# Second expert choice of a two-layer kernel: from one exact top-256 sort to a threshold search by pairs of batches

## The diff under test

Batches are taken in two pairs. For a pair, affinities are copied so that 128 partitions hold 16 (batch, expert) rows eight times over, each copy testing another threshold: ten passes fix the 30 bits of the 256th largest affinity, three bits each (a count on VectorE, one small matmul, small VectorE operations). Masks, rank products, one-hot tables and list products then give the token lists. For pair 0 the first five passes stand in the attention's rounds for tiles 27 to 31, the others in its draining rounds; for pair 1 they stand between expert products of steps 2 to 5. Gates travel with the gathered rows (8 more columns of `n_rows`). Expert blocks now go through all 8 experts for pair 0, then again for pair 1, so each block loads and splits its own weights; the first block's up weights are split during attention.

```diff
-        aff = sb("aff", [P, S // P // 2, 2, B, E])
-        gval = sb("gval", [P, 2 * S // E // P, B * E])
+        aff = sb("aff", [P, B // 2, S // P, 2, E])
...
+        PE_ORDER = [("transposes_out", 5), ("turn2", 3), ("tail_a", 6), ("outputs0", 3), ("transposes_in", 0), ("scores0", 1),
+                    ("outputs1", 3), ("turn0", 2), ("outputs2", 3), ("turn1", 2), ("scores1", 0), ("tail_b", 6), ("logits", 6)]
+        ACT_ORDER = [("exps1", 2), ("probs_high0", 3), ("shares_exp", 5), ("exps0", 2), ("probs_high1", 3), ("copy_out", 5),
+                     ("high_in", 0), ("weights_high", 0), ("shares_copy", 5), ("probs_high2", 3)]
+        DVE_ORDER = [("stats_in", 0), ("normalise_out", 6), ("moments_in", 0), ("residual", 5), ("shares_max", 5), ("probs_low0", 4),
+                     ("tail_a", 7), ("stats_out", 5), ("moments_out", 5), ("largest1", 2), ("reciprocals", 3), ("probs_low1", 4),
+                     ("maxima1", 2), ("low_in", 1), ("probs_low2", 4), ("largest0", 2), ("digit", 2), ("maxima0", 2),
+                     ("shares_div", 5), ("count", 2), ("normalise_in", 0), ("tables", 0), ("weights_low", 2), ("tail_b", 7)]
...
+        def load_up(sp, j):
+            wait(sp, d_wl, FT1 * j)
+            sp.dma_start(w1u[:], a["w1"][j % E][:, 0:WU]).then_inc(d_w[0], 16)
...
+                if t == 14:
+                    load_up(sp, 1)
+                if t == 26:
+                    gates_sync(sp, 0)
...
+        def choose_pe(pe, q, p, bank0, bank1):
+            pe.wait_ge(k_dve, ready_at(q, p))
+            if p < DIGITS:
+                last = pe.matmul(bank0[:, 0:1], same[:].rearrange("p c n -> p (c n)"), passed[:], start=True, stop=True)
+            elif p == THR:
+                last = pe.transpose(bank0[:, 0:RB], thrb[0:RB, :], ident[0:RB, 0:RB])
+            elif p == RANKS:
+                rank1 = bank1[:, 0:2 * NI * RB].rearrange("p (n c) -> p n c", n=2)
+                both1 = mask2[:].rearrange("p n i c -> p n (i c)")
+                pe.matmul(rank1, tri1[:], both1, start=True, stop=False)
+                for i in range(1, NI):
+                    pe.matmul(rank1[:, :, i * RB:], ones1[:], both1[:, :, 0:(NI - i) * RB], start=False, stop=False)
+                for i in range(NI):
+                    last = pe.matmul(rank1[:, 1, :].rearrange("p (i c) -> p i c", c=RB), ones1[:],
+                                     mask2[:, 0, i, :].unsqueeze(1).to_broadcast([P, NI, RB]), start=False, stop=i == NI - 1)
+            elif p == FILL:
+                for b in range(2):
+                    for i in range(NI):
+                        cols = slice(i * RB + b * E, i * RB + b * E + E)
+                        last = pe.matmul(bank0[:, b * P:(b + 1) * P], hotA[:, cols, :].rearrange("p e a -> p (e a)"),
+                                         hotC[:, cols, :].rearrange("p e c -> p (e c)"), start=i == 0, stop=i == NI - 1)
+            else:
+                for b in range(2):
+                    last = pe.matmul(bank1[:, b * RB:(b + 1) * RB], turned[:, b].rearrange("p a c -> p (a c)"), of_eh[:],
+                                     start=True, stop=True)
+            last.then_inc(k_pe, 1)
...
+        def gates_act(act, q):
+            if q == 0:
+                act.wait_ge(k_set, SETS)
+            else:
+                act.wait_ge(k_gate, 16)
+            act.activation(affs[:], aff[:, q].rearrange("p i b e -> p b i e"), ACT.Copy, scale=thg[:, 0:1]).then_inc(k_act, 1)
+        def gates_sync(sp, q):
+            sp.wait_ge(k_act, A_GATE * (q + 1))
+            sp.dma_start(n_rows[q * 2 * S:(q + 1) * 2 * S, D:D + E].rearrange("(t p) e -> p t e", p=P),
...
+        def count(dve, ch, q, i):
...
+            at = cdig[:, 0:1] if i == 0 else cand[:]
+            ch(dve.tensor_scalar(junk[:], atr[:], at.bitcast(F32), None, ALU.is_ge, ALU.add, accum_out=cnt1[:]))
+            ch(dve.tensor_scalar(passed[:], cnt1[:], CAP - 0.5, None, ALU.is_ge))
+        def choose_dve(dve, ch, q, p, bank0, bank1):
+            dve.wait_ge(k_pe, PSTEPS * q + ROWS + p + 1)
+            one = slice(q, q + 1)
+            if p < DIGITS:
+                ch(dve.tensor_scalar(dig[:], bank0[:, 0:1], -1.0, float(8 ** (DIGITS - 1 - p)), ALU.add, ALU.mult))
+                if p + 1 < DIGITS:
+                    ch(dve.scalar_tensor_tensor(cand[:], dig[:], thr1[:, one], cdig[:, p + 1:p + 2], ALU.bitwise_or, ALU.bitwise_or))
+                ch(dve.tensor_tensor(thr1[:, one], thr1[:, one], dig[:], ALU.bitwise_or))
+                if p + 1 == DIGITS:
+                    ch(dve.tensor_copy(thrb[:], thr1[:, one].bitcast(F32).to_broadcast([P, P])))
+            elif p == THR:
+                limit = bank0[:, 0:RB].unsqueeze(1).to_broadcast([P, NI, RB])
+                mine = aff[:, q].rearrange("p i b e -> p i (b e)")
+                ch(dve.tensor_tensor(mask2[:, 0], mine, limit, ALU.is_gt))
+                ch(dve.tensor_tensor(mask2[:, 1], mine, limit, ALU.is_equal))
+            elif p == RANKS:
+                rank1 = bank1[:, 0:2 * NI * RB].rearrange("p (n c) -> p n c", n=2)
+                ch(dve.scalar_tensor_tensor(slot2[:], rank1, -FAR, mask2[:].rearrange("p n i c -> p n (i c)"), ALU.add, ALU.mult))
+                ch(dve.scalar_tensor_tensor(sloti[:], slot2[:, 0], FAR, slot2[:, 1], ALU.add, ALU.add))
+                ch(dve.tensor_scalar(sa[:], sloti[:], 4, None, ALU.logical_shift_right))
+                ch(dve.tensor_scalar(sc_[:], sloti[:], 15, None, ALU.bitwise_and))
+                nums = iota16[:].unsqueeze(1).to_broadcast([P, NI * RB, 16])
+                ch(dve.tensor_tensor(hotA[:], sa[:].unsqueeze(2).to_broadcast([P, NI * RB, 16]), nums, ALU.is_equal))
+                ch(dve.tensor_tensor(hotC[:], sc_[:].unsqueeze(2).to_broadcast([P, NI * RB, 16]), nums, ALU.is_equal))
+                values = hotC[:].rearrange("p (i c) n -> p i (c n)", i=NI)
+                ch(dve.tensor_tensor(values, values, tokv[:].unsqueeze(2).to_broadcast([P, NI, RB * 16]), ALU.mult))
+            elif p == FILL:
+                ch(dve.tensor_tensor(own[:], bank0[:, 0:2 * P].rearrange("p (b e c) -> p b e c", b=2, e=E),
+                                     of_e[:].unsqueeze(1).unsqueeze(3).to_broadcast([P, 2, E, 16]), ALU.mult))
+                ch(dve.tensor_reduce(toks[:], own[:].rearrange("p b e c -> p b c e"), AX.X, ALU.add))
+                ch(dve.tensor_tensor(turned[:], toks[:].unsqueeze(2).to_broadcast([P, 2, 8, 16]),
+                                     of_a8[:].unsqueeze(1).unsqueeze(3).to_broadcast([P, 2, 8, 16]), ALU.mult))
+            else:
+                for b in range(2):
+                    at = (2 * q + b) * E
+                    ch(dve.tensor_scalar(gidx[:, :, at:at + E].rearrange("p h e -> p e h"),
+                                         bank1[:, b * RB:(b + 1) * RB].rearrange("p (e h) -> p e h", h=SLT),
+                                         float((2 * q + b) * S), None, ALU.add))
+                ch.end()
...
+        FIRST_DIGIT = 27
+        ROWS_AT = ((0, 23), (1, 24), (0, 24), (1, 25))
+        TAIL = {(27, "a"): 5, (27, "b"): 6, (28, "a"): 7, (28, "b"): 8, (29, "a"): 9, (29, "b"): THR, (30, "a"): RANKS}
...
+            def weights_high(t, par):
+                f = t - 4
+                if not 0 <= f < FT1:
+                    return
+                act.wait_ge(d_w[0], 16)
+                cols = slice(f * UC, (f + 1) * UC)
+                act.activation(upA[0][:, cols], w1u[:, cols], ACT.Copy, scale=SW).then_inc(d_wh, 1)
...
+                    if half == 0 and t >= FIRST_DIGIT:
+                        choose_pe(pe, 0, t - FIRST_DIGIT, inA[0], inA[1])
...
+            def weights_low(t, par):
+                f = t - 4
+                if not 0 <= f < FT1:
+                    return
+                cols = slice(f * UC, (f + 1) * UC)
+                dve.wait_ge(d_wh, f + 1)
+                dve.scalar_tensor_tensor(upA[1][:, cols], w1u[:, cols], SW, upA[0][:, cols], ALU.mult, ALU.subtract).then_inc(d_wl, 1)
...
+        LATER = {(2, "f2"): 0, (2, "f5"): 1, (3, "f2"): 2, (3, "f5"): 3, (3, "n1"): 4, (3, "n2"): 5, (3, "n3"): 6,
+                 (4, "f2"): 7, (4, "f5"): 8, (4, "n1"): 9, (4, "n2"): THR, (4, "n3"): RANKS, (5, "f5"): FILL, (5, "n1"): TURN}
...
-        def topk_vector(dve):
-            ch = Chain(dve, k_dve, 0, KSTEPS)
-            dve.wait_ge(k_pe, 1)
-            ch(dve.tensor_copy(at_[:], psA[:]))
-            for r in range(ROUNDS):
-                cols = slice(8 * r, 8 * r + 8)
-                ch(dve.max(tv[:, cols], at_[:]))
-                ch(dve.max_index(ti[:, cols], tv[:, cols], at_[:]))
-                ch(dve.match_replace(at_[:], tv[:, cols], at_[:], -1.0))
...
+            choose_pe(pe, 0, FILL, drain0, drain1)
+            choose_pe(pe, 0, TURN, drain0, drain1)
+            for n in range(ROWS):
+                rows_pe(pe, 1, n, [psYb[:, n, k * P:(k + 1) * P] for k in range(2)])
+        def topk_vector(dve, first):
```

(194 more changed lines are left out.)

306 lines of the change are left out of this document (189 added, 117 removed).

## The computation

```python
logits = jnp.einsum('bsd,ed->bse', x, gate_w)                   # x: layer-normed, 8 experts
affinity = jnp.transpose(jax.nn.softmax(logits, axis=-1), (0, 2, 1))
gating, idx = jax.lax.top_k(affinity, 256)                      # per batch and expert
x_in = x[bidx, idx]
h = silu(einsum('bekd,eid->beki', x_in, w_gate)) * einsum('bekd,eid->beki', x_in, w_up)
x_e = jnp.einsum('beki,edi->bekd', h, w_down)
out = zeros_like(x).at[bidx, idx].add(gating[..., None] * x_e)  # then x + tanh(g) * out
```

## The kernel as it stood

| | us |
|---|---|
| median of 3 (lowest to highest) | 1474.0 (1468.41 to 1474.72) |
| profiled execution, its own time | 1473.07 |
| span of the profile | 1471.2 |
| TensorE busy in the span | 1284.8 (87%) |
| VectorE busy | 856.3 (58%) |
| ScalarE busy | 707.5 (48%) |
| mean granted TensorE clock, share of full | 0.92 |

### Its profile

The page is one execution under the profiler, slowest core; times in us unless marked ns, Lnnn a source line. Parts: engine busy times, 40 slices in busy tenths (PEclk is TensorE's granted clock), DMA queues, the critical chain, the costliest instruction groups (busy, mean ns, idle before and its releaser), DMA issues. The chain is left out here.

```text
span 1471.2 us, 28934 instructions
## 1 busy us (share of the span) xinstructions
PE 1284.8 (87%) x9764; PEld 969.4 (66%) x9765; DVE 856.3 (58%) x1981; ACT 707.5 (48%) x2160; POOL 630.8 (43%) x645
## 2 busy tenths in 40 slices
PE   6866699999999987999999900499999999999997
PEld 3655588789999775888888700246655556665555
DVE  2887654655555575777777689364444445444431
ACT  3765233432233465888888630154444445444431
POOL 2287677666666512554554330312333222233213
PEclk8666699999999988999999955699999999999998
DMA  5658344644343330000101120313333322432112
GB/s 144 211 148 208 63 58 64 157 59 67 61 63 65 44 116 1 30 31 30 38 30 37 37 93 0 128 58 100 90 80 86 76 71 71 112 80 38 30 15 29
DMA packets 75102, 107.46 MB, mean 73 GB/s; under 512 B 20278, under 2 KB 66876, under 8 KB 71932
## 3 DMA queue, kind: packets, MB, share of 16 engines
q0 software_dynamic: 29312, 37.31, 16.3%
q1 hardware_dynamic: 44700, 68.62, 15.0%
q10 hardware_dynamic: 992, 0.27, 0.1%
HBM read 69.65 MB, written 36.52 MB: 72 GB/s over the span
## 5 line engine op out<-in xcount | busy, mean ns | idle before, releaser
L1788 POOL DMA_INDIRECT out_x<-yo,gidx x64 | 100.8, 1575 | 327.5 <-ACT yo L1872 317.8
L1911 DVE SCALAR_TENSOR_TENSOR hid<-psU,sil 128x512 f32<-128x512 f32 x128 | 88.5, 691 | 261.4 <-ACT sil L1861 261.4
L981 POOL DMA_INDIRECT x_rows<-yo,tabs x78 | 125.0, 1602 | 92.9 <-ACT yo L1053 71.9
L1441 ACT ACTIVATE pr<-psS,mx 128x77 f32<-128x77 f32 x512 | 158.2, 349 | 0.7 <-DVE mx L1573 0.6
L1861 ACT ACTIVATE sil<-psG 128x512 f32<-128x512 f32 x128 | 76.4, 597 | 162.6 <-PE psU L126 162.6
L125 PE MATMUL psYb<-W1l,hh 128*128 128x256 f16 x512 | 139.6, 273 | 0.0
L124 PE MATMUL psYb<-W1h,hh 128*128 128x256 f16 x512 | 139.6, 273 | 0.0
L126 PE MATMUL psYb<-W1h,hl 128*128 128x256 f16 x512 | 139.6, 273 | 0.0
L1080 DVE SCALAR_TENSOR_TENSOR hid<-psU,sil 128x512 f32<-128x512 f32 x78 | 53.8, 690 | 128.5 <-ACT sil L1044 128.4
L1441 ACT ACTIVATION_READ_ACCUMULATOR pr<-psS,mx 128x1 f32 x512 | 118.3, 231 | 0.0
L1044 ACT ACTIVATE sil<-psG 128x512 f32<-128x512 f32 x78 | 46.5, 596 | 134.6 <-PE psU L126 134.6
(11 more groups left out here) (335 smaller groups left out, 3974.3 us busy)
## 6 DMA issues: line engine op xcount, KB each, us to landing
w1s<-in_w SPq DMA_DIRECT2D x16, 1536.0 KB, 6.5
stage<-in_w SPq DMA_DIRECT2D x8, 1536.0 KB, 9.0
X<-in_x SPq DMA_DIRECT2D x8, 512.0 KB, 8.8
n_rows<-xc SPq DMA_DIRECT2D x8, 512.0 KB, 10.0
x_rows<-X SPq DMA_DIRECT2D x8, 512.0 KB, 11.6
X<-x_rows SPq DMA_DIRECT2D x8, 512.0 KB, 8.1
out_x<-X SPq DMA_DIRECT2D x32, 128.0 KB, 1.7
n_rows<-xn SPq DMA_DIRECT2D x32, 128.0 KB, 1.8
```

The lines of the kernel that those rows point to most:

```text
L981: pool.indirect_dma_start(x1_rows[:, :], bass.IndirectOffsetOnAxis(tabs[:, j, n, 0:1], 0), yo[:, par, n, :], None, compute_op=ALU.add).the ...
L1441: ins = act.activation(pr1[:, par, h * LK:(h + 1) * LK], psS1[:, q, i * LK:(i + 1) * LK], ACT.Exp, bias=mx1[:, h:h + 1], scale=1.0 / (SX * ...
L1788: pool.indirect_dma_start(out_rows[:, :], bass.IndirectOffsetOnAxis(gidx[:, half, col:col + 1], 0), yo1[:, j % 2, n, :], None, compute_op= ...
L1911: dve.scalar_tensor_tensor(hid1[:, f % 2, :], psU1[f % 2][:], SH / (SX * SW), sil1[:, f % 2, :], ALU.mult, ALU.mult).then_inc(d_hid, 1)
```

## On the chip

New time over old: 0.9844, so faster.

The changed kernel takes 1449.98 us, median of four executions (1447.45 to 1452.21), against 1474.16 us before (four executions, 1468.41 to 1474.72): a ratio of 0.9844, 95% interval 0.9815 to 0.9874. It is faster by about 24 us or 1.6 per cent, where 39 us or 2.6 per cent were forecast. The profiled execution took 1452.21 us (span 1450.5).

The account below looks back on a forecast made before the run. TensorE was taken to bound this part, with a hole while it waits for VectorE's selection and the first gathered rows; 1474 - 58 + 4 + 12 + 3 = 1435 us, 1410 to 1460 in 8 cases of 10.

Parts of the forecast that it names:

- the serial selection of 32 rounds on VectorE: Between second attention and experts: TensorE waits 74.9 us for it; about 20 us stays open instead, gain about 55 to 60.
- late digits: After the attention's last tile: last digits and the threshold take about 6 us beyond the draining tiles.
- 4 for the attention: Inside attention: ScalarE gets some 9 us of copies and conversions, busy 84 of 100 us before; perhaps 4 us shows.
- the second search: Expert steps 2 to 5: TensorE waits between down products and while list building holds VectorE; about 12 us given back.
- the weight split: Expert blocks: weights split for every block, twice as often, mostly within down products and transposes; 3 us in all.
- the sum: Whole kernel: 1474 - 58 + 4 + 12 + 3 = 1435 us.
- The list building after the last tile: After the last attention tile: rank products 3 us, three wide passes 8 us, list products and index tail 4 us.
- The wait for the gather: Before the experts: TensorE's 9.3 us wait for the first gathered rows remains.
- at worst 70: Expert steps' ends: weight split running 5 us past the down products in 14 blocks returns 70 us, about 1505 us.

## Review

### Why the prediction was right in direction and too large by 15 us

The main cause of the gain is what was forecast: the serial selection of 32 rounds on VectorE, through which TensorE sat idle for 74.9 us, is off the path. Cutting that loop to 4 rounds in the kernel before took 55.8 us off by itself, and in the changed kernel the way from the last gate logits to the first silu of the experts (ScalarE's activation of a block's first products) fell from 99.0 to 28.6 us, by 70.4 us. Of these, 49.5 us went back, where the prediction had given back 25: 6 for late digits, 4 for the attention, 12 for the second search and 3 for the weight split. The gain fell short of the forecast because two of these costs were priced too low, the late digits (18.8 us) and the second search (18.9 us), and because 7.7 us at one block were not foreseen.

The saving itself came out larger than the 64 us in the sum (58 net of the 6 for late digits), and this hid part of the error. The sum started from TensorE's wait of 74.9 us, but 83.4 us lay between the last gate logits and the last index of the lists, since softmax before and merging behind the rounds were on the path too; 13.2 us remain.

- *The list building after the last tile takes about 15 us (rank products 3, wide passes 8, the rest 4).* Right: from the first rank product at 867.5 us to the last index at 882.5 us it took 15.0 us. The wait for the gather stayed: 7.1 us from the last index to the first transpose in both kernels.
- *The last digits and the threshold add about 6 us beyond the draining tiles.* This step failed. The draining rounds of the attention, those that take in no new tile, took 39.8 us instead of 21.0, and 22.2 us with five digits instead of ten, so that no threshold pass (a count on VectorE, a one-column product on TensorE, the digit on VectorE) stood in them. The sum had priced a pass at 2.7 us of its own work. In two engines' fixed orders the passes followed each other at 4.7 to 8.5 us, since TensorE's part stood behind attention products and VectorE's count in front of the next tile's work; and TensorE's granted clock fell from 1.00 to between 0.5 and 0.8, which slowed those products themselves. In full rounds, where other tiles' work covers the waits, five passes cost 1.1 us together.
- *ScalarE's copies and conversions show by about 4 us inside the attention.* The size is right, the place only in part. The full rounds took 4.9 us more (213.4 against 208.5 us between the first gate logits and the last that stand in a full round). The rounds with weight conversions that these logits time kept their 8.34 us; 3.3 us fell on the two rounds in which the first pair's affinities are normalised and copied, where TensorE waited 0.8 us for VectorE and 1.6 us for ScalarE's copy, and 1.1 us on the rounds with passes.
- *The second search costs about 12 us inside the first expert steps.* The places were right, the size was not: 18.9 us, all of which went when the second search was left out (block intervals 27.0, 32.1, 32.1, 32.1 us). As a price of idle time the 12 us were close: TensorE was idle for 14.0 us of the first four block intervals with the search and for 3.5 us without it. The sum left out what follows a wait. After one of 3.98 us TensorE ran at half clock until 5.5 us later, and wait and slower matmuls together cost 6.9 us.
- *The split of weights for every block costs 3 us, or at worst 70.* It cost nothing: 32.1 us for a steady block in both kernels. The prediction scaled a slice of 512 columns to 0.65 us; in proportion to the columns its row of 0.514 us for 384 gives 0.69, and ScalarE took 0.62 us. VectorE ends the up weights some 9 us after the up products, between 2 and 3 us before TensorE asks for them.
- *Not foreseen:* 7.7 us at block 8, where TensorE jumps back to the start of its loop over the expert blocks. It idled 4.99 us with nothing to wait for and then ran at half clock. Written out without the loop, the interval is 32.1 instead of 39.8 us. It is no price of the search: padding of 100 instructions brought the stall into the kernel without a second search, which had the same loop and no stall, and padding of 154 instructions took it from the kernel with one. What decides is where the loop lies in the instruction stream.

By stretches: -0.8 + 4.9 + 18.8 - 70.4 + 18.9 + 7.7 = -20.9 us in the two profiled executions, whose spans differ by 20.7 us; the medians differ by 24.2 us, since the profiled execution lies 2.2 us above the median after and 1.1 us below it before.

The measured 1449.98 us lies inside the stated 1410 to 1460 us. The chance of 0.92 for "faster" was too sure: a gain of 1.6 per cent counts as "the same" where 2 per cent is the bar, an outcome that got 0.03, and the forecast of 2.6 per cent stood close to that bar.

### What to carry to other kernels

A serial chain that is spread over other work costs, at each step, the place of its instructions in each engine's order, not its own time. Five passes of this chain cost 1.1 us in full rounds and 17.6 us in draining ones, so put its steps where other work covers the waits, and have it finished before the pipeline drains (leaving the late passes out was tried here, moving them forward was not). Price such a wait of TensorE with the clock that it loses: waits of 4 to 5 us cost 6.9 to 7.7 us here. When one iteration of a loop is slower than all the others and no engine is late, look at the jump before looking at the data, and move or unroll the loop.

### What the runs showed of the hardware

The jump back to the loop's start cost TensorE 5.0 us in three runs and nothing in four others with the same loop of four steps (among them the kernel before, whose steps differ a little); 19 to 20 instruction packets were fetched between 1060 and 1400 us in the first group, 10 to 11 in the second. The kernel with this loop written out fetched 17 and did not wait, so it is not the number of packets alone. That the idle time is a fetch that the jump has to wait for is argued from this, not shown. The Trainium skill, page "Runtime: NRT & Kernel Launch", section "Instruction fetch mechanics", says that a taken branch whose target lies outside the prefetched window has to wait for a DMA fetch. The traces are in line with it, and add that 100 instructions of padding ahead of the loop brought the wait and 154 took it away.

In the kernel before with 4 of its 32 rounds, two copies of 256 fp32 columns on VectorE took 3.09 and 6.07 us instead of 0.28 us beside two GpSimd subtractions, and ended about 0.15 us behind one each; the max, index and replace passes beside the same subtractions kept 0.686, 0.677 and 0.668 us. The Trainium skill, page "SBUF — State Buffer", section "SBUF: two separate sides", describes a port pair that the two engines hold exclusively for a whole instruction, the loser being blocked, fp32 copies among those that need it. The two long copies agree with it. A third, of 224 columns, which repeats 32 of them, took 0.38 us beside the same subtraction and was not held; why it escaped, no run shows.
